# Spreading the first image's row scores over the steps of a front phase

## What was changed

HEAD_STEPS and its uneven list are gone. Head b - 2 is made in step b for b = 2 to 14, one unit a token tile. Head 13 comes in the projection of step 14 (a unit behind every second piece), heads 14 and 15 in the projection of step 15, a unit behind each piece. The steps at which groups are cut and slots are loaded follow, and the fourth group is cut and turned in the first step of the attention, as later images' groups are. Ones come by two transfers from memory, into the three rows that are read, where VectorE set 32 rows per slot. The fourth low half of x moves from the second piece of step b's projection to the place behind xt_lo in step b + 1.

```diff
-HEAD_STEPS = [(), (), (0,), (1,), (2,), (3,), (4, 5), (6,), (7,), (8,), (9, 10), (11,), (12,), (13,), (14, 15), ()]
-GROUP_STEPS = [b for g in range(4) for b, heads in enumerate(HEAD_STEPS) if 4 * g + 3 in heads]
-SLOT_STEPS = [1] + [b - 1 for b in GROUP_STEPS[:3]]
+GROUP_STEPS = (5, 9, 13)
+SLOT_STEPS = (1, 4, 8, 12)
+def token_unit(b, t):
+    return (b - 2, t) if b >= 2 else None
+def project_unit(b, n):
+    if b == B - 2:
+        return (B - 3, n // 2) if n % 2 else None
+    return (B - 2 + n // 4, n % 4) if b == B - 1 else None
...
 # front, SyncE
+                    first.ones(0)          # in step 1
...
+                    first.ones(1)          # in step 15, after slot(1, 2)
...
-            first.maxima(3)
...
 # front, VectorE
                 transposed(b)
...
-                if 2 <= b < 6:
-                    first.ones(b - 2)
-                if b == B - 1:
-                    for slot in range(4, 8):
-                        first.ones(slot)
...
+                if b and ahead >= 1:
+                    split_low(b + 1, 1 - s, NT - 2)
                 if ahead >= 1:
...
-                        for r, unit in first_units(b, t):
-                            first.maxima(r, unit)
+                        if token_unit(b, t):
+                            first.maxima(*token_unit(b, t))
...
                 for n in range(QK):
                     remainder(b, s, n)
-                    if n == 1 and ahead >= 2:
-                        split_low(b + 2, s, NT - 2)
+                    if project_unit(b, n):
+                        first.maxima(*project_unit(b, n))
                     if n:
                         low(b, s, n - 1)
...
 # front, TensorE: behind each token tile, and behind each piece of the projection
-                    for r, unit in first_units(b - 1, t):
-                        first.rows(r, unit)
+                    if token_unit(b - 1, t):
+                        first.rows(*token_unit(b - 1, t))
...
+                    if project_unit(b, n):
+                        first.rows(*project_unit(b, n))
...
 # attention
-        def has_turn(b, g, cur, nxt):
-            return nxt if g else cur and b > 0
+        def has_turn(g, cur, nxt):
+            return nxt if g else cur
...
+            def ones(s):
+                sp.dma_start((ks_even, ks_odd)[s][ROWS:ROWS + PARTS].rearrange("r g h t -> r (g h t)").bitcast(F32), a["ones_bf"])\
+                  .then_inc(ones_set[s], 16)
...
-                    pe.wait_ge(rows_done, GROUPS)
...
-                            pe.wait_ge(ones_set, GROUPS * (b + 1))
+                            pe.wait_ge(ones_set[b], 16)
```

More of the change, by code:

```diff
@@ L64, in region @@
     return take
-HEAD_STEPS = [(), (), (0,), (1,), (2,), (3,), (4, 5), (6,), (7,), (8,), (9, 10), (11,), (12,), (13,), (14, 15), ()]
-GROUP_STEPS = [b for g in range(4) for b, heads in enumerate(HEAD_STEPS) if 4 * g + 3 in heads]
-SLOT_STEPS = [1] + [b - 1 for b in GROUP_STEPS[:3]]
-def first_units(b, t):
-    units = [(r, unit) for r in HEAD_STEPS[b] for unit in range(4)] if b >= 0 else []
-    return units[t * len(units) // 4:(t + 1) * len(units) // 4]
+GROUP_STEPS = (5, 9, 13)
[6 more added lines that the diff above has]
+    return (B - 2 + n // 4, n % 4) if b == B - 1 else None
 def front_phase(nc, a, scratch, ctx, bank):
@@ L393, in step @@
                     stats_of(b + 1, 1 - s, NT - 2)
-                    for r, unit in first_units(b, NT - 2):
-                        first.maxima(r, unit)
+                    if token_unit(b, NT - 2):
+                        first.maxima(*token_unit(b, NT - 2))
                     variance(b + 1)
@@ L588, in attention_phase @@
         filled = sem("b_filled")
-        ones_set = sem("b_ones_set")
+        ones_set = [sem(f"b_ones_set{s}") for s in range(2)]
         slot_loaded = [sem(f"b_slot_loaded{n}") for n in range(SLOTS)]
@@ L686, in step @@
                         load_v(b + 1)
-                    if has_turn(b, g, cur, nxt):
+                    if has_turn(g, cur, nxt):
                         m = 4 * b + g + 3
@@ L705, in attend @@
                 sp.wait_ge(h2_stored, 16 * B)
-            return First(constants=constants, output_weights=output_weights, slot=lambda s, g: load_slot(s, g, s * GROUPS + g),
+            return First(constants=constants, output_weights=output_weights, ones=ones, slot=lambda s, g: load_slot(s, g, s * GROUPS + g),
                          values=lambda: load_v(0), residuals=residuals,
@@ L831, in row_maxima @@
                 last.then_inc(mx_read, 1)
-            def ones(slot):
-                nc.vector.memset(ks(slot)[ROWS:P], 1.0).then_inc(ones_set, 1)
             def first_turned(g):
@@ L872, in step @@
                     part, t = TAIL.get(r, (None, None)) if prev else (None, None)
-                    turn = has_turn(b, g, cur, nxt)
+                    turn = has_turn(g, cur, nxt)
                     n = NT * (b - 1) + t if part is not None else None
@@ L917, in step @@
                           .then_inc(rows_done, 1)
-            return First(constants=constants, ones=ones, maxima=lambda r, unit: row_maxima(0, r, unit), turned=first_turned,
+            return First(constants=constants, maxima=lambda r, unit: row_maxima(0, r, unit), turned=first_turned,
                          pieces=first_pieces), lambda: iterate(dve, step)
@@ L1032, in step @@
                     if nxt:
-                        if j == 2 and has_turn(b, g, cur, nxt):
+                        if j == 2 and has_turn(g, cur, nxt):
                             pe.wait_ge(rows_done, m + 1)
@@ L1048, in step @@
                         rows_of_scores(b + 1, 1 - s, r, 3)
-                    if j == 1 and has_turn(b, g, cur, nxt):
+                    if j == 1 and has_turn(g, cur, nxt):
                         pe.wait_ge(piece_done, CUTS * (m + 1))
@@ L1794, in layout @@
         "b_o": cont(np.broadcast_to(get("L0_attn_bo"), (P, C))),
+        "ones_bf": np.full((PARTS, 8 * T), 0x3F803F80, np.uint32).view(np.float32),
         "consts": cont(np.stack([np.eye(P), np.triu(np.full((P, P), MASKED), 1)], axis=1).astype(np.float32)),
```

## The program it belongs to

```python
def reference(x, txt, ...):                        # x: 16 x 512 x 256 x 4, txt: 16 x 128 x 256, float32
    h = einsum('bhid,oi,od->bho', x, weighted_sum, weight)   # 512 image tokens of 256 channels
    h = concatenate([h, txt], axis=1)                        # 640 tokens
    h = h + attention(layernorm(h))    # 16 heads of 16, causal, softmax over 640 keys
    h = h + experts(layernorm(h))      # 16 experts, routed q, k, v and output projections
    return h
```

## The kernel as it stood

| | before |
|---|---|
| time, median of 3 runs | 3610.34 us (3610.01 to 3613.64) |
| profiled execution | 3607.97 us, span 3606.2 us |
| TensorE matmuls busy | 3464.6 us (96%) |
| VectorE busy | 2823.3 us (78%) |
| ScalarE busy | 1030.9 us (29%) |
| GpSimd busy | 536.8 us (15%) |
| DMA packets | 231.96 MB, mean 64 GB/s |

### Its profile

The page is one execution under the profiler, slowest core; times in us unless marked ns, Lnnn a source line. Parts: engine busy times, 40 slices in busy tenths (PEclk is TensorE's granted clock), DMA queues, the critical chain, the costliest instruction groups (busy, mean ns, idle before and its releaser), DMA issues.

```text
span 3606.2 us, 61945 instructions
## 1 busy us (share of the span) xinstructions
PE 3464.6 (96%) x24532; PEld 2910.1 (81%) x24532; DVE 2823.3 (78%) x6503; ACT 1030.9 (29%) x1606; POOL 536.8 (15%) x795
## 2 busy tenths in 40 slices
PE   7999989999999998699999999999999999999998
PEld 7888855555555555699999999999999999999996
DVE  6777788888888884577787788778778878878876
ACT  4555555555555565110110110110010011011012
POOL 0000022323232323100000000000000000000002
PEclk9999999999999999799999999999999999999999
DMA  6666454344444440200000000000000000000000
GB/s 216 220 206 224 163 145 97 92 111 93 110 94 103 97 106 24 99 33 8 23 15 10 21 16 23 8 15 23 8 16 23 8 15 23 8 23 16 14 2 23
DMA packets 99505, 231.96 MB, mean 64 GB/s; under 512 B 13392, under 2 KB 53968, under 8 KB 99216
## 3 DMA queue, kind: packets, MB, share of 16 engines
q1 hardware_dynamic: 99216, 228.00, 21.8%
HBM read 153.59 MB, written 74.38 MB: 63 GB/s over the span
## 4 chain that ended last, share of the span: by engine, by line
PE 55%; DVE 3%; issue 1%; ACT 0%; POOL 0%; DMA 0%; POOLq 0%; DVEq 0%
PE c_q_ps L1677 12%; PE c_q_ps L1679 12%; PE c_q_ps L1678 12%; PE c_y_ps L1735 4%; PE c_y_ps L1736 4%; PE c_y_ps L1737 4%; PE c_y_ps L1712 2%; PE c_y_ps L1707 1%; DVE c_h_res L1651 1%; PE c_x_ps L1697 1%; PE c_x_ps L1698 1%; PE c_x_ps L1699 1%; PE c_x_ps L1746 1%; PE c_x_ps L1757 1%; PE c_x_ps L1756 1%
## 5 line engine op out<-in xcount | busy, mean ns | idle before, releaser
L1677 PE MATMUL c_q_ps<-c_p_hi,c_xt_hi 128*128 128x384 f32 x2560 | 886.9, 346 | 9.7 <-DVE c_qkv L1495 4.9
L1679 PE MATMUL c_q_ps<-c_p_hi,c_xt_lo 128*128 128x384 f32 x2560 | 867.7, 339 | 0.0
L1678 PE MATMUL c_q_ps<-c_p_lo,c_xt_hi 128*128 128x384 f32 x2560 | 864.9, 338 | 0.0
L828 DVE TENSOR_REDUCE b_neg_max<-ab_ps 128x1 f32<-128x512 f32 (+3 forms) x1536 | 685.7, 483 | 107.7 <-PE ab_ps L951 80.4
L1677 PEld LDWEIGHTS c_q_ps<-c_p_hi,c_xt_hi 128*128 128x128 f32 x2560 | 484.0, 189 | 44.5 <-issue 10.6
L1678 PEld LDWEIGHTS c_q_ps<-c_p_lo,c_xt_hi 128*128 128x128 f32 x2560 | 484.5, 189 | 25.2
L1679 PEld LDWEIGHTS c_q_ps<-c_p_hi,c_xt_lo 128*128 128x128 f32 x2560 | 483.9, 189 | 0.0
L1498 DVE SCALAR_TENSOR_TENSOR c_qkv<-c_q_ps,c_w,c_qkv 128x384 f32<-128x384 f32 x600 | 368.6, 616 | 102.8 <-PE c_q_ps L1679 99.0
L1498 DVE SCALAR_TENSOR_TENSOR c_qkv_odd<-c_q_ps,c_w,c_qkv_odd 128x384 f32<-128x384 f32 x525 | 323.7, 616 | 91.2 <-PE c_q_ps L1679 77.2
L1651 DVE SCALAR_TENSOR_TENSOR c_h_res<-c_y_ps,c_wn,c_h_res 128x256 f32<-128x256 f32 x609 | 293.4, 482 | 42.1 <-PE c_y_ps L1737 8.5
L791 ACT ACTIVATE b_ex_odd<-ab_ps 128x1024 f32<-128x1024 f32 (+1 forms) x256 | 248.5, 971 | 173.0 <-PE ab_ps L971 168.5
(11 more groups left out here) (231 smaller groups left out, 6110.8 us busy)
## 6 DMA issues: line engine op xcount, KB each, us to landing
a_x_in<-x_t SPq DMA_DIRECT2D x16, 2048.0 KB, 9.5
s_pieces<-a_pieces SPq DMA_DIRECT2D x16, 1920.0 KB, 6.9
s_h<-a_h SPq DMA_DIRECT2D x16, 640.0 KB, 10.8
s_v<-a_v_out SPq DMA_DIRECT2D x16, 640.0 KB, 7.8
b_v_in<-s_v SPq DMA_DIRECT2D x16, 640.0 KB, 12.3
b_h<-s_h SPq DMA_DIRECT2D x16, 640.0 KB, 4.0
s_h<-b_h SPq DMA_DIRECT2D x16, 640.0 KB, 2.9
c_h_ln<-s_h SPq DMA_DIRECT2D x16, 640.0 KB, 3.9
```

The costliest lines, as they stand in the source:

```text
L828: last = nc.vector.tensor_reduce(neg_max[:, g % 2, j, to:to + 1], mx_bank[:, unit % 2 if b else 0, col:col + k1 - k0], AX.X, ALU.max, nega ...
L1677: nc.tensor.matmul(dst, xt_hi[:, s, c, rows], p_hi[:, c, e], start=(c == 0), stop=False)
L1678: nc.tensor.matmul(dst, xt_hi[:, s, c, rows], p_lo[:, c, e], start=False, stop=False)
L1679: last = nc.tensor.matmul(dst, xt_lo[:, s, c, rows], p_hi[:, c, e], start=False, stop=(c == NC - 1))
```

## On the chip

Run time went down by 0.99%.

The kernel after takes 3577.49 us (median of 4 runs, 3575.94 to 3579.73) against 3611.99 us before (the median with a fourth run added to the three known beforehand); the ratio is 0.9901, with a 95% interval of 0.9888 to 0.9915. That is 34.5 us less, where 40 were forecast. The profiled execution took 3579.73 us, with a span of 3578.0.

A forecast was written before the change was run, and what follows sets the result against it. The front was taken as a chain of steps, with the token part set by TensorE and the projection by VectorE. Savings of 14 + 14 + 4 + 4.6 + 6 - 3, about 40 us, gave 3570 us, range 3557 to 3590.

The forecast's parts named there:

- step 15: Last projection: four VectorE settings of ones hold it up about 11 us, eight units instead take about 5.5; 6 us saved.
- Low half: Projection: moving the low half of x, 1.22 us, behind xt_lo takes about 1 us off each of 14 steps, 14 us.
- Two heads in a step: Steps 6 and 10 with one head each save about 7, 14 us together; step 14 saves 4 us.
- Ones in steps 2 to 5: Four steps of the front save about 1.2 us each once VectorE no longer sets ones: 4.6 us.
- Text rows: Steps following a slot load: rows already late make three shorter steps wait about 1 us longer each, 3 us lost.

## Looking back

### Why the prediction was right, and where it was off

**The direction and the causes were right.** A gain of 40 us was forecast; 34.5 were measured (3611.99 to 3577.49 us). By its end, the first exponential of the attention, the front had gained 38.6 us, and three causes share that about equally. The fourth low half of x, moved out of the projection, gave 13.0. Heads spread to one a step gave 17.9 in the three steps that had two, less 5.3 for the units that now stand in the last projection: 12.6. Ones no longer set by VectorE gave 4.5 in steps 2 to 5 and 7.9 in step 15: 12.4. Undone one at a time in the kernel after, they bring the whole time to 3589.40 us (low half), 3593.88 (heads) and 3586.32 (ones; at the end of the front 20.0 us are lost there, since the settings then share their place with the moved low half).

**The sum came closer than its terms.** At the end of the front 39.6 us were forecast and 38.6 measured. Part of that is luck: step 15 gave 3.4 us less than forecast, and a loss of 3 us forecast for late text rows did not show.

**Low half: forecast 14 us, measured 13.0.** The step was forecast to have a token part set by TensorE and a projection set by VectorE, so that 1.22 us taken out of the projection would shorten it by about 1 us. A plain step went from 26.04 to 25.01 us with the same work, and back to 26.04 with this operation put back alone. Behind xt_lo, VectorE's first operation of the step, it costs nothing: with nearly all of it left out there, the step stayed at 25.02 us. TensorE's matmuls are now busy for 24.77 of 25.01 us.
The Trainium skill, "Trainium Kernel Development and Optimization", section "Performance Expectations", warns that matmul busy time is a bad metric for the distance to the roofline, because matmuls are pipelined, and prefers weight loads' busy share and MFU (arithmetic done as a share of the peak). The trace agrees in part: the matmul share was already 97% (25.14 of 26.04) while moving a VectorE operation could still shorten the step by 1.03 us. The weight loads' share then rose from 94% (24.38 of 26.04) to 97% (24.17 of 25.01), but the matmul share rose too, to 99% (24.77 of 25.01).

**Two heads in a step: forecast 14 and 4 us, right.** Steps 6 and 10 fell from 33.07 and 32.96 us to 25.36 and 25.34, 15.3 us together. With the low half put back alone they took 26.36 and 26.37, so 13.3 us are the heads' and 2.0 the low half's; step 14 saved 4.6. Two units in one token tile share one bank, so the second is computed only after the first is reduced: a tile took 4.95 us with two units against 3.21 with one. TensorE's busy time in step 6 fell by only 2.2 us (27.24 to 25.02), so most of the 7.7 us was waiting. The work reappears in the last projections at a lower price: eight units in step 15 lengthen it by 5.3 us (15.72 us without them, 21.02 with).

**The term that was mis-sized: step 15, forecast 6 us, measured 2.6.** The prediction took four settings of ones by VectorE to hold the last projection up by their full 11 us, and eight score units, which come there instead, to cost 5.5. The units were sized right (5.3). The settings were not. With them put back alone the stretch from the last xt_lo to the first exponential took 29.92 us instead of 21.02, so they cost 8.9 beside the units; without units it was 23.60 us with the settings and 15.72 without, so 7.9. The 2 to 3 us missing from the 11 fit time in which VectorE would have waited anyway: in the kernel after it has nothing to do for 2.68 us behind xt_lo, until ScalarE hands over the first piece:

```profile
421.62 1.49 DVE L354 TENSOR_TENSOR a_xt_lo<-ab_ps,a_xt_hi 128x1280 fp32r<-128x1280 f32 x1 [2.66 <-ACT a_xt_hi L261]
425.80 0.55 DVE L362 SCALAR_TENSOR_TENSOR a_rest<-ab_ps,a_bias_qk,a_pieces 128x320 f32<-128x320 f32 x1 [2.68 <-ACT a_pieces L267]
```

The granted clock in this stretch rose only from 0.78 to 0.84, so TensorE still begins the last projection at the lower of its two levels: its matmuls of 320 columns take 0.47 us there and 0.31 later on.

**Ones in steps 2 to 5: forecast 4.6 us, right.** With the low half put back alone these steps took 105.63 us against 110.12 before, 4.5 less. With both changes they saved 7.5, against 8.6 forecast.

**Text rows: forecast 3 us lost, no net loss seen.** The forecast was that text rows, which arrive late in steps behind a slot load, would hold up three shorter steps 1 us longer each. Only step 5 shows it: VectorE waits 2.20 us for the rows and the step takes 26.80 us against 25.02 for step 4, a loss of 1.8, where it was 1.1 with the low half put back alone (27.12 against 26.04). The loss scatters: with the low half left out the step took 28.81. The steps behind the two later loads (9 and 13) take 25.03, and the 0.5 us that step 8 lost before (26.57 against 26.04) is gone.

**What the sum left out: 2.0 us given back in the attention.** It takes 1007.8 us against 1005.8 (from the first exponential to the first Q, K and V matmul of the experts). The loss stands at one place, some 40 us in, where TensorE waits for GpSimd, which masks a group only after it has prepared V of the next image, and V arrives late. Before:

```profile
POOL b_v_pad_odd L748 <- DMA b_v_in<-s_v: 10.4, 1, 10.4
...
PE ab_ps L994 <- POOL b_ex_even L736: 2.4, 1, 2.4
```

And after:

```profile
POOL b_v_pad_odd L757 <- DMA b_v_in<-s_v: 12.5, 1, 12.5
...
PE ab_ps L999 <- POOL b_ex_even L745: 4.5, 1, 4.5
```

In the 20 us that begin 40 us behind the first exponential the granted clock was 0.91 before and 0.83 after; with the ones set by VectorE again the wait was 1.6 us, the clock 1.00 there, and the attention took 1002.5 us. V's load is issued 26.5 us behind the first exponential instead of 19.8, and lands in 12.9 us instead of 17.4. On SyncE's queue it stands behind the turned rows of the fourth group, which now go out 22.9 us behind the first exponential instead of 11.1. The fourth group's turn, which the change put into this phase, is not the whole reason: with it back in the front (the old schedule of heads) the load was issued at 21.6 us and took 16.9, the wait was 3.8 us and the attention 1007.9. What sets the time at which V lands was not settled.

**The rest, 36.6 us at the experts against 34.5 in the medians, is within the scatter of the experts.** Their code is unchanged, and in the six profiled executions of this study (before, after and four variants of the kernel after) they took 2118.4 to 2127.6 us; the kernel after has the longest of these, with a granted clock of 0.98 and 0.99 in two long windows where the kernel before has 0.99 and 1.00. So the profiled spans differ by 28.2 us only, and a gain in the front is better read at the end of the front.

### What to carry to other kernels

Price an operation by the part of the step it stands in: 1.22 us of VectorE work cost 1.03 us a step in the projection that VectorE set, and nothing in the token part of the same step that TensorE set. The slack there holds only so much, so moves into it do not add up: with a setting of ones beside it the step took 27.33 us, no less than the 27.22 with the low half still in the projection, and beside two heads the low half gained 0.2 us. When a blocker is removed, subtract what the engine would have waited there anyway, here 2.7 us for ScalarE.

### What was not expected of the hardware

A short wait of TensorE can cost more through its clock, and the same wait does not always do so. With the ones set by VectorE again TensorE stood still for 3.02 us in step 2 and for 2.16 in step 3, and in the 2 us behind each wait its granted clock was 0.50, which is 1.2 of 2.4 GHz; it was back at 1.00 within 6 and 4.1 us of the wait's end. These steps were 5.4 and 3.7 us longer than in the kernel after. In step 4 TensorE stood still for 2.16 us as well, the clock stayed at 1.00, and the step was 2.3 us longer. So the length of the wait alone does not tell, and what else decides it these runs do not show.
